# Twenty-three expert blocks behind a routing stage: five of them are listed once 12 of 16 tiles are routed, and the bias product moves behind the last block

## What was changed

EARLY = 5 and ER = 3 are new. Once the first three rounds (12 tiles, 3072 pairs) are counted, at least five blocks of 256 rows are full, wherever the tokens go: 3072 rows less at most 255 for each of eight experts leave more than four blocks' rows.

- **List in two parts.** blocks_of(True) on VectorE lists the first five full blocks of the first 12 tiles, between the attention division and the residual addition of the last batch. blocks_of(False) lists the other 18 behind the last round, less what has been taken. Both take a count matmul, now in the x_ps bank.
- **SyncE** copies the weights of blocks 0 and 1, waits for the sends of the first three rounds only (one semaphore for each round now, `sent[r]`), reads the rows of blocks 0 to 4 with the weights of 2 and 3 between, then issues the eight fills, and goes on with block 4's weights and block 5's rows once the last round is sent.
- **GpSimd** issues all eight sends of round 0 in batch 5 and of round 1 in batch 7; the weight splits of batches 5 to 7 move. The second norm of the last two batches (6 and 7) goes to VectorE (norm2_of).
- **Routing steps** move two steps later, two of them into the next batch. The rank matmuls go from step 3 to step 8, the transposes xn2T_of in even batches from step 8 to step 10, the logits from 10 to 12 or 14. These transposes now write the at_ps bank, and the transposes of the attention output wait for their copy.
- **The bias product** runs behind the last block, with banks and buffers that are free then.
- **y2** has a new layout, in which a quarter is 4 KB without a gap in each partition; all four read-backs are issued by SyncE.

```diff
+EARLY = 5
+ER = 3
@@ SyncE
-            sp.wait_ge(ends_done, 1)
+            sp.wait_ge(list_done, 2)
...
-            for e in range(E):
-                ...
-            sp.wait_ge(list_done, 2)
-            for k in range(2):
-                w1_of(k)
-            sp.wait_ge(sent[0], 16 * T)
-            sp.wait_ge(sent[1], 16 * T)
-            sp.wait_ge(filled, 16 * (E + 1))
-            for k in range(2):
-                rows_of(k)
-            for k in range(2, WS):
-                w1_of(k)
-                rows_of(k)
-            for k in range(WS, NB):
+            w1_of(0)
+            w1_of(1)
+            for r in range(ER):
+                sp.wait_ge(sent[r], 32 * RT)
+            rows_of(0)
+            rows_of(1)
+            w1_of(2)
+            rows_of(2)
+            w1_of(3)
+            rows_of(3)
+            rows_of(4)
+
+            sp.wait_ge(ends_done, 1)
+            for e in range(E):
+                ...
+            sp.wait_ge(list_done, 4)
+            w1_of(4)
+            for r in range(ER, NR):
+                sp.wait_ge(sent[r], 32 * RT)
+            sp.wait_ge(filled, 16 * (E + 1))
+            for k in range(EARLY, NB):
                 rows_of(k)
                 w1_of(k)
...
-            for g in range(0, NG, 2):
-                sp.dma_start(y_in[:, g, :, :], yv[:, :, g * GT:(g + 1) * GT]).then_inc(y_back[g], 16)
+            for g in range(NG):
+                sp.dma_start(y_in[:, g, :, :].rearrange("p c n -> p (c n)"), yv[:, g, :]).then_inc(y_back[g], 16)
@@ GpSimd, the batch loop and behind it
-                if b >= 4:
-                    send((b - 4) // 2, b % 2)
-                w_lo_of(b)
-            norm_of(B - 2)
+                if b <= 4:
+                    w_lo_of(b)
+                if b == 5:
+                    send(0, 0)
+                    send(0, 1)
+                if b == 6:
+                    w_lo_of(5)
+                    w_lo_of(6)
+                if b == 7:
+                    w_lo_of(7)
+                    send(1, 0)
+                    send(1, 1)
+            rstd2_of(B - 2)
+            dest_of(B - 2)
             send(NR - 2, 0)
-            norm_of(B - 1)
+            rstd2_of(B - 1)
+            dest_of(B - 1)
@@ VectorE
+            def norm2_of(b):
+                dve.wait_ge(l2_rstd, b + 1)
+                ...
+                dve.wait_ge(sent[b // 2 - 2], 32 * RT)
+                for j in range(TPB):
+                    ...
+                    dve.tensor_scalar(xn2[:, k, 0, at + j, 0:D], x_all[:, t, :], mv2[:, j, 0:1], rstd2[:, j:j + 1],
+                                      ALU.subtract, ALU.mult).then_inc(l2_xn, 1)
...
-            before = {11: lmax_of, 12: shift_of, 13: top_of, 14: top_index_of, 15: topf_of}
-            behind = {0: chosen_of, 1: mask_of, 2: run_of, 3: lsum_of, 4: rsum_of, 5: rank_of, 6: prod_of, 7: pos_of,
-                      8: posu_of, 9: gates_of}
+            before = {13: lmax_of, 14: shift_of, 15: top_of}
+            behind = {0: top_index_of, 1: topf_of, 2: chosen_of, 3: mask_of, 4: run_of, 5: lsum_of, 6: rsum_of,
+                      9: rank_of, 10: prod_of, 11: pos_of, 12: posu_of, 13: gates_of}
...
             posu_of(r)
+            norm2_of(B - 2)
             den_of(B - 1)
             rden_of(B - 1)
             attn_of(B - 1)
+            dve.wait_ge(wlo_done, 2 * E)
+            blocks_of(True)
             x1_of(B - 1)
             l2_stats_of(B - 1)
             l2_mv_of(B - 1)
+            norm2_of(B - 1)
@@ TensorE
-                    if b in (4, 6) and u == 3:
+                    if b in (4, 6) and u == 8:
...
                     if b >= 1 and u == 11:
+                        if b >= 2:
+                            pe.wait_ge(xn2T_sb, b - 1)
                         attnT_of(b - 1)
@@ host
-    dest = (T * np.arange(P)[:, None, None] + np.arange(T)[None, None, :]
-            + T * P * np.arange(2)[None, :, None]).astype(np.uint32)
+    t = np.arange(T)
+    dest = (2 * T * np.arange(P)[:, None, None] + (t // TG * 2 * TG + t % TG)[None, None, :]
+            + TG * np.arange(2)[None, :, None]).astype(np.uint32)
```

More of the change, by code:

```diff
@@ L53 @@
 NG = T // TG
-CV = dict(expert=(0, E), base=(E, 2 * E), thr=(2 * E, 3 * E), one=(3 * E, 4 * E),
-          blk=(4 * E, 4 * E + NB), blkrow=(4 * E + NB, 4 * E + 2 * NB))
-CV_COLS = 4 * E + 2 * NB
+CV = dict(expert=(0, E), base=(E, 2 * E), thr=(2 * E, 3 * E), one=(3 * E, 4 * E), full=(4 * E, 5 * E),
+          following=(5 * E, 6 * E), blk=(6 * E, 6 * E + NB), blkrow=(6 * E + NB, 6 * E + 2 * NB))
+CV_COLS = 6 * E + 2 * NB
 def build(nc, x, wqkvT, proj3, woT, bout, wr, wcat, b1, b2, ident, upper, cvec, dest, xg, y2, out):
@@ L190, in build @@
         rank_ps = x_ps[:, T * E:2 * T * E].rearrange("p (t e) -> p t e", e=E)
+        count_ps = [x_ps[:, 2 * T * E + E * i:2 * T * E + E * (i + 1)] for i in range(2)]
         consts_in = sem("consts_in")
@@ L259, in build @@
         dest_set = sem("dest_set")
+        taken_set = sem("taken_set")
         xn2_twice = sem("xn2_twice")
-        sent = [sem("sent_first"), sem("sent_second")]
+        sent = [sem(f"sent_{r}") for r in range(NR)]
         count_mm = sem("count_mm")
+        counted = sem("counted")
         list_done = sem("list_done")
@@ L437, in norm_of, with dest_of @@
                 pool.tensor_tensor(rstd2[:], rstd2[:], half_neg[:, 0:TPB], ALU.pow).then_inc(l2_rstd, 1)
+            def dest_of(b):
+                k, at = b // 2 % 2, TPB * (b % 2)
+                if b >= 4:
+                    pool.wait_ge(sent[b // 2 - 2], 32 * RT)
+                for c in range(2):
+                    pool.tensor_copy(xn2_u[:, k, c, at:at + TPB, D], dest_s[:, c, b * TPB:(b + 1) * TPB]).then_inc(dest_set, 1)
+            def norm_of(b):
+                rstd2_of(b)
                 pool.wait_ge(l2_rstd, b + 1)
@@ L442, in norm_of @@
                     pool.wait_ge(xn2_twice, b - 3)
-                    for c in range(2):
-                        pool.wait_ge(sent[c], 16 * RT * (b // 2 - 1))
+                    pool.wait_ge(sent[b // 2 - 2], 32 * RT)
                 for j in range(TPB):
@@ L786, in _ @@
[L786 to L794 removed]
+            blocks_of(False)
@@ L849, in _ @@
             for g in range(NG):
+                dve.wait_ge(bias_mm, g + 1)
+                dve.tensor_tensor(x_g[:, g, :], feat_ps[:, g, :], x_g[:, g, :], ALU.add).then_inc(bias_done, 1)
+            for g in range(NG):
+                dve.wait_ge(bias_done, g + 1)
                 dve.wait_ge(y_back[g], 16)
@@ L958, in _ @@
             act.activation(warm[:], half_neg[:, 0:1], ACT.Gelu_apprx_tanh)
-            for g in range(NG):
-                act.wait_ge(gateT_ps, g + 1)
-                act.copy(gate_T[:, g, :], (kv_ps, at_ps)[g % 2][0:E, :]).then_inc(gateT_sb, 1)
             def x_hi_of(k):
@@ L1272, in _ @@
             down(NB - 1)
+            pe.wait_ge(gate_done, 1)
+            pe.wait_ge(xlo_done, NB)
+            for g in range(NG):
+                if g >= 2:
+                    pe.wait_ge(gateT_sb, g - 1)
+                for t in range(TG):
+                    mm = pe.transpose(xT_ps[g % 2][0:E, t * P:(t + 1) * P], gate[:, g * TG + t, :], ident_s[:])
+                mm.then_inc(gateT_ps, 1)
+            pe.wait_ge(gelu_done, C * NB)
+            for g in range(NG):
+                pe.wait_ge(gateT_sb, g + 1)
+                for t in range(TG):
+                    mm = pe.matmul(feat_ps[:, g, t * P:(t + 1) * P], gate_T[:, g, t * P:(t + 1) * P], b2_s[:],
+                                   start=True, stop=True)
+                mm.then_inc(bias_mm, 1)
 _OUT = (B, N, D)
```

191 lines of the change are left out of this document (107 added, 84 removed).

## The program it belongs to

```python
x = x + attention(layernorm(x))   # 16 heads of 8; elu features of 128; linear attention
x = x + ffn(layernorm(x))

logits = xf @ w_router                     # 8 experts
probs = softmax(logits); topk_w, topk_idx = top_k(probs, 2)
weights = sum(topk_w[..., None] * one_hot(topk_idx))
h = gelu(einsum('te,ieh->tih', xf, w1) + b1)        # 128 -> 512
out = einsum('tih,ihe->tie', h, w2) + b2            # 512 -> 128
ffn = sum(out * weights[..., None], axis=1)
```

## Where the time went without the edit

| what | value |
|---|---|
| median of 3 runs | 298.28 us |
| the three runs | 296.09, 298.28, 299.92 us |
| the profiled execution | 298.75 us |
| its span, first to last instruction | 296.7 us |
| mean granted TensorE clock | 0.872 of full speed |
| busy: PE, DVE, ACT, POOL | 237.6, 203.3, 178.9, 155.8 us |
| end of the batch loop on VectorE | 145.26 us |
| first block's rows transposed | 181.81 us |
| last matmul | 275.4 us |

### One profiled run, no edit

How to read it: one execution, slowest core, us unless ns; L and a number is a source line. 1 busy time by engine, 2 the same in 40 slices (tenths; PEclk the granted TensorE clock), 3 DMA queues, 4 the chain that set the end, 5 groups by cost and what they waited for, 6 DMA issues and landing times. The chain is left out here.

```text
span 296.7 us, 6272 instructions
## 1 busy us (share of the span) xinstructions
PE 237.6 (80%) x1944; PEld 171.0 (58%) x1944; DVE 203.3 (69%) x539; ACT 178.9 (60%) x412; POOL 155.8 (53%) x181
## 2 busy tenths in 40 slices
PE   6599999999989998999732494699989998899100
PEld 2266546464536654555322293598979997899100
DVE  2878788989875699988833522676867776766115
ACT  1265898988854789687413111777868876867000
POOL 5598312345240875478788540036647775757600
PEclk9699999999965699999895555999999999999755
DMA  6924224243432144510010355556556665630075
GB/s 191 265 69 105 66 58 122 64 115 87 112 92 71 47 111 141 136 36 17 21 37 27 118 181 179 186 189 211 181 180 197 210 205 181 215 123 20 0 217 207
DMA packets 30208, 37.02 MB, mean 125 GB/s; under 512 B 8167, under 2 KB 24051, under 8 KB 30080
## 3 DMA queue, kind: packets, MB, share of 16 engines
q1 hardware_dynamic: 27136, 31.34, 35.2%
q0 software_dynamic: 2496, 4.24, 4.5%
q10 hardware_dynamic: 544, 1.05, 1.2%
HBM read 11.73 MB, written 7.39 MB: 64 GB/s over the span
## 5 line engine op out<-in xcount | busy, mean ns | idle before, releaser
L701 DVE SCALAR_TENSOR_TENSOR feats<-exps,feat_ps 128x512 f32<-128x512 f32 x128 | 85.5, 679 | 15.4 <-ACT exps L919 13.0
L919 ACT ACTIVATE exps<-feat_ps 128x512 f32<-128x512 f32 x128 | 75.1, 610 | 23.4 <-PE feat_ps L1065 12.4
L501 POOL DMA_INDIRECT y<-exps,tag x46 | 56.9, 1237 | 49.1 <-DVE tag L821 41.5
L470 POOL DMA_INDIRECT xg<-xn,posu x32 | 32.2, 1006 | 23.6 <-DVE xn L690 15.0
L987 ACT ACTIVATE feats<-feat_ps,b_blk 128x256 f32<-128x256 f32 x92 | 36.2, 476 | 5.3 <-PE feat_ps L1245 5.1
L814 DVE TENSOR_TENSOR qk_lo<-feats,qk_hi 128x512 fp32r<-128x512 f32 x46 | 31.8, 692 | 1.9 <-ACT qk_hi L994 0.5
L1065 PE MATMUL feat_ps<-stack,proj_st 97*128 97x256 f32 x128 | 31.2, 341 | 0.0
L1061 PE MATMUL feat_ps<-proj_st,stack 97*128 97x512 f32 x64 | 31.0, 515 | 0.2
L1073 PE MATMUL kv_ps<-feats,v_z 128*32 128x128 f32 x512 | 28.9, 301 | 0.0
L1243 PE MATMUL feat_ps<-qk_hi,stack 128*128 128x256 f32 x92 | 27.8, 302 | 0.0
L1244 PE MATMUL feat_ps<-qk_lo,stack 128*128 128x256 f32 x92 | 26.5, 288 | 0.0
(11 more groups left out here) (150 smaller groups left out, 476.0 us busy)
## 6 DMA issues: line engine op xcount, KB each, us to landing
stack<-w SPq DMA_DIRECT2D x23, 512.0 KB
w_raw<-wcat SPq DMA_DIRECT2D x8, 512.0 KB, 3.9
stack<-qk_hi SPq DMA_DIRECT2D x64, 64.0 KB, 2.0
v_all<-xg SPq DMA_DIRECT2D x23, 130.0 KB, 2.2
stack<-qk_lo SPq DMA_DIRECT2D x32, 64.0 KB, 2.0
xg<-fill SPq DMA_DIRECT2D x9, 130.0 KB, 2.6
feats<-y SPq DMA_DIRECT2D x2, 512.0 KB, 7.3
feats<-y ACTq DMA_DIRECT2D x2, 512.0 KB, 7.7
```

The costliest lines, as they stand in the source:

```text
L470: pool.indirect_dma_start(out=xg, out_offset=bass.IndirectOffsetOnAxis(posu[:, t, c:c + 1], 0), in_=xn2[:, r % 2, c, t - t0, :], in_offset ...
L501: pool.indirect_dma_start(out=y2, out_offset=bass.IndirectOffsetOnAxis(tag_u[:, k % MS, j, 0:1], 0), in_=y_out[s][:, j, :], in_offset=None ...
L701: dve.scalar_tensor_tensor(out=feats[:, u % FR, :], in0=exps[:, u % RING, :], scalar=1.0, in1=feat_ps[:, u % RING, :], op0=ALU.min, op1=AL ...
L919: act.activation(exps[:, u % RING, :], feat_ps[:, u % RING, :], ACT.Exp, bias=-1.0).then_inc(exp_done, 1)
```

## Expected

Four limits: VectorE and TensorE in the batches, routing of the last tiles, SyncE's queue in the blocks, scatter and read-back at the end. 6.7 + 4.7 + 1.4 = 12.8 off 298.75, less 0.47: 285.5 us, range 280.5 to 293.5.

## Timing with the edit

Faster: a run takes 5.9% less time than it did.

The changed kernel takes 282.9 us, the median of 4 runs (279.35 to 285.45), beside 299.1 (296.09 to 301.31) of the kernel before in the same comparison: a ratio of 0.941 over the shorter runs of each, with a 95% interval of 0.924 to 0.957. The forecast was 285.5, with a range of 280.5 to 293.5. The profiled execution took 281.44, of which 279.6 are its span.

The account below looks back on a forecast made before the run.

Parts of the forecast that it names:

- Batch 4: Rank matmuls moved later end TensorE's stand for VectorE's mask and the clock fall behind it: 6.7 us gained, bounds 0 and 8.3.
- I therefore give nothing for the 1.3 us stands themselves, since VectorE is the late engine: In batches 4 and 6, removing TensorE's waits for the mask gains 0 by itself; only the clock counts, 6.73 us.
- The bound of 8.3: Upper bound for batch 4: it comes down to TensorE's 13.46 us of busy time in batch 6.
- signs of being wrong: Granted clock of 0.5 in any batch, SyncE waiting for TensorE in the block stage, or block 0's rows later than 170.
- The Trainium skill's rule: Clock falls come from DMA waits between matmul bursts, longer than the mask stand; by it batch 4's fall would stay.
- Rival 1: Batch 4's fall stays, from another cause or another small stand in its place: 292.2 us, chance 0.20.
- Batches 5 to 7: Attention batches behind batch 4: forecast gain 0.
- rival 4: New wait before the attention transposes makes TensorE stand in even batches: 298.9 with one added fall, 305.6 from two; chance 0.04.
- From the batches to the last send: Batch 7 to last routing: new list and norms fit the slack, last sends stay at 165 to 175; 0.5 earlier to 3 later.
- Early blocks: First row read 14.0 us earlier, but eight fills enter SyncE's queue: block 5's rows 4.7 earlier, bounds 3.3 and 4.9.
- Bias product: Behind the last block, 12.0 us at half clock hidden under 12.8 of last scatter and read-back: costs nothing, at most 12.
- Read-back: y2 read-back at the end keeps 8.66 us; two additions instead of four behind it: 1.4 gained, bounds 3 gained, 2 lost.

Follow-up runs that it names:

- the ranks alone: Kernel before with only the rank matmuls of batches 4 and 6 moved from step 3 to 5, their followers two steps later: 298.87 us, ratio 1.005.
- the run with both moves: Kernel before with later rank matmuls, product to gates at steps 13 to 15, and GpSimd's sends behind its norm in batches 5 and 7: 291.98 us.
- the run with the old read-back: Changed kernel with the y2 read-back alone undone: old layout, 2 KB pieces, two quarters issued by SyncE and two by ScalarE: 283.64 us.

## Afterwards

### Why the prediction was right, and where it was not

- **Batch 4.** The mechanism is right, as a tendency: in all thirteen profiles TensorE has twelve stands of 0.91 to 2.42 us inside the batches 1 to 7; eleven are followed by half clock, and none of these batches shows half clock without one. The size was 8.48, not 6.7. The step that failed is "I therefore give nothing for the 1.3 us stands themselves, since VectorE is the late engine". Batch 6 of before, taken as the yardstick, had such a stand itself, and without it takes 13.02. The bound of 8.3, from TensorE's busy time, was nearly the answer. One of the prediction's own signs of being wrong did appear, half clock in a batch: 3.5 us of it from the end of batch 6 on, behind a new stand.
- **The Trainium skill's rule**, weighed there, laid such falls to longer waits for DMA ("TensorE: Matmul & The Clock Gate", "HAM oscillation — how this bites in real kernels"). Here the falls came behind waits for VectorE and GpSimd, and putting one such stand back brought its fall back: the measurement decides against it as the account of these falls.
- **Rival 1, another stand in its place**, is what the ranks alone would have brought. The move of the sends, which the prediction treated only as part of the later chain, is what kept it away (the run with both moves also has the product to the gates four or five steps further on, so the sends are not quite alone in it).
- **Batches 5 to 7** stayed level, but for another reason than forecast: about 2 us of the removed stand and 2.5 lost again to VectorE's long instruction and the half clock behind it. The prediction had no price for that collision, and whether it strikes is partly luck, as the run with the old read-back shows. The wait before the attention transposes (rival 4) cost nothing: no idle time stands before them.
- **From the batches to the last send.** Forecast level, with bounds of 0.5 earlier to 3 later; the last send is issued 1.71 later behind the loop (30.42 for 28.71). VectorE's norm of batch 6 ended 6.5 behind the loop, not 5.4. The early list took 2.5 us, for 3.0 estimated, but the residual addition behind it then stood for TensorE's out-projection, which ran at half clock (at full before), and the sum had no term for that:

```profile
145.66 0.42 DVE L617 TENSOR_TENSOR x_all<-mix_ps,x_all 128x256 f32<-128x256 f32 x1 [1.14 <-PE mix_ps L1178]
```

- **Early blocks.** 3.63 gained, for 4.7, inside the bounds. The missing 1.1 is 0.7 at the first row read (20.96 behind the loop, where 20.2 were forecast, as round 2's sends ended 1.0 later than the sum had them) and 0.4 from there to block 5 (23.19, for 22.8). Counted from the last send the gain is 5.34, less its 1.71. The steps stand: first rows 13.3 earlier behind the batches (14 forecast), fills of 8.5 on the path, a stand of 8.04 (8 forecast), 3.81 a block behind it (3.87).
- **Bias product.** Hidden, as forecast. It took 7.8 us (260.25 to 268.09, the end of the last addition), not 12, since TensorE came to it at full clock and fell to half only for the last 2 us, under a cover of 11.1.
- **Read-back.** 2.3 for 1.4, inside its bounds, but not by the path forecast. The step "the bytes stay, so I keep 8.66 us" failed: counted from the landing of the last scatter, the third quarter is there after 7.0 us (274.17 less 267.20) for 9.2 (291.31 less 282.10). Behind it still stand four additions, as before, not two; all eight run almost without a pause from the first quarter on, which comes 4.2 behind the last scatter for 6.1.

The sum came out 4.3 short of the two profiles' 17.1: 1.8 from batch 4, 2.2 from the start and batches 1 to 3, the rest from small terms of both signs. The 1.27 of the start is chance. So it is partly luck that the median came within 2.6 us of the forecast: the gain of the profiles is larger than all upper bounds of the sum together (8.3, 4.9 and 3, 16.2), and the 280.5 at the end of the range is lower than these bounds make it (298.28 less 16.2 is 282.1).

### What to carry to other kernels

Before work is pulled forward, ask which queue issues it and what else must pass through that queue: five blocks started some 13 us earlier and gained 3, because eight fills moved onto the queue that sets the pace. When a stand is taken away, look for the next engine that was late behind it; here the ranks alone gained nothing that could be told until GpSimd's sends moved with them. And look at instructions that are ten times their median: two engines may be excluding one another there, and the cure is a few steps' shift in the order.

### What the runs showed of the hardware that was not expected

- VectorE instructions of 8 to 64 elements with two SBUF operands took 1.06 to 2.45 us beside GpSimd's 128x512 weight split, in eight of the profiles, for 0.16 to 0.31 clear of it.
- Stands of TensorE between 0.91 and 2.42 us inside the batches 1 to 7 were followed by half clock in all cases but one: the 1.28 of rows 1. The half clock lasted 3.5 to 7 us in some (118.5 to 122 in after) and 14 to 34 in others (84.10 to about 101 in the kernel before), with TensorE busy all through in both. Length of stand and length of fall don't go together in these runs.
